# A transformer block on eight cores: prefix loads on a second queue, q, k and v in column groups, and one root for tile 0's LayerNorm

## The chip, the cores and the metric

The kernel runs on all eight NeuronCores of one Trainium2 chip, each core with its own share of the tokens and no exchange between them. The metric is device time in microseconds of the slowest core. An engine is written as in the profile: PE is TensorE (PEld its weight loads), DVE is VectorE, ACT is ScalarE, POOL is GpSimd, SP is SyncE, which here only issues DMAs.

## The reference, cut to what matters

```python
# x: 4 sequences of 2048 tokens, 256 features; all float32
qkv = x @ qkv_w.T + qkv_b                  # 48 columns: q, k, v of 16 each
wei = where(tril, q @ k.T, 0)              # causal, no softmax
out = tile(wei @ v, 16 heads)              # one head, repeated 16 times
x   = layernorm(x + out @ proj_w.T + proj_b)
...                                        # then 2 shared and 16 routed experts, top 4 by softmax,
x   = layernorm(x + shared + routed)       # 256 -> 128 -> 256 with exact gelu
```

## The kernel before, in words

A core owns 1024 tokens, half of one sequence, as two tiles of 512; a tile is four chunks of 128 tokens. The half that comes first in the sequence is also loaded by both cores of a pair as the *prefix* (two blocks of 512 tokens), because attention without softmax needs of the earlier tokens only the 16x16 sum of k times v; a core that owns the first half multiplies it by zero.

The *front* of a tile makes its first LayerNorm's output, x1. PE projects q, k, v of the tile (`project`, L575), transposes k and v to tokens (`front_tok`), multiplies k by q in each chunk (`front_scores`), projects the prefix (`prefix_kv`, L605), applies the masked scores to v (`front_within`), collects the states of k times v (`prefix_state`, `front_ds`), applies them to q (`front_across`), and multiplies by the summed projection weights (`front_proj`, L695) on top of a transposed copy of x (`residual`). Each result goes from PSUM to SBUF through ACT or DVE before PE can use it. Matrices that need float32 accuracy are split into a high and a low part (`split` on ACT, `split_low` on POOL or DVE) and multiplied three times. DVE takes mean and variance (`stats`, `moments`, `var_eps`), POOL takes the inverse root (`rstd`, L354), and x1 is written by ACT and DVE, transposed by PE (`front_x1t`) and split.

After tile 0's front comes `opening` (L790): the router of tile 0, the first experts and, between them, the end of tile 1's front. Then `tile(0)` and `tile(1)` run the 18 experts, an `up` (6 matmuls, L749) and a `down` (12 matmuls, L767) at a time.

The order is written out by hand: every engine runs its own list in order, and semaphores hold an instruction until what it reads is there. `warm` (L557) and `keep` (L562) are matmuls whose result nobody reads. In the front, `att` and `proj_at` say which PSUM bank holds which product. All loads are issued by SP, on one queue, in this order: weights of q, k, v, the two halves of tile 0's x, the two prefix blocks, projection and router weights, tile 1's x, expert weights.

Of the kernel before, what the change touches and what calls it, by code (L numbers as in the profile page):

```python
# [14 lines left out]
ALU = mybir.AluOpType  # L15
ACT = mybir.ActivationFunctionType
# [16 lines left out]
QKV = KV + HS  # L33
BLOCK = 2 * QD
NB = P // BLOCK
# [20 lines left out]
WARM = (9, 2, 4)  # L56
# [3 lines left out]
def build(nc, xt, xt_prefix, kvq, proj_rout, up_t, down_t, out):  # L60
    ctx = ExitStack()
    with ctx:
# [37 lines left out]
        b_kvq, b_pre, follows = (kvq_sb[:, KH * QKV + i:KH * QKV + i + 1] for i in range(3))  # L100
# [5 lines left out]
        q_t, kv_t = sb("q_t", [HS + 1, T]), sb("kv_t", [KV, T])  # L106
# [7 lines left out]
        neg_mean = sb("neg_mean", [P, NCH])  # L114
        before = sb("before", [HS, HS])
        state = sb("state", [HS + 1, NCH, QD])
# [19 lines left out]
        acc = [bank(f"acc{i}") for i in range(2)]  # L136
        up_ps = [bank(f"up_ps{i}") for i in range(NUP)]
        m0, m1, m2 = (bank(f"m{i}") for i in range(3))
# [5 lines left out]
        xt0_in = sem("xt0_in")  # L144
# [13 lines left out]
        neg_done, centred, x1_by_act = sem("neg_done"), sem("centred"), sem("x1_by_act")  # L158
# [8 lines left out]
        qkv_ps, tok_ps, ds_ps, scores_ps = sem("qkv_ps"), sem("tok_ps"), sem("ds_ps"), sem("scores_ps")  # L167
# [5 lines left out]
        ones_done, q_done, ohi_done = sem("ones_done"), sem("q_done"), sem("ohi_done")  # L173
# [64 lines left out]
        att = [(m0, m1, up_ps[1], m2, acc[1]), (up_ps[2], acc[1], up_ps[2], up_ps[2], acc[1])]  # L238
        QKV_PS, SCORES, TOKENS, STATES, OUT = 0, 1, 2, 3, 4
        pre_ps = (up_ps[0], up_ps[2])  # L240
        wst_ps_bank = up_ps[1]
        NST = NCH + 1

        proj_at = (((m0, 0), (acc[0], 0), (m2, 0), (up_ps[0], 0)), ((m0, 0), (acc[0], 0), (m2, 0), (acc[1], 0)))
        heads_at = [slice(c * QD, (c + 1) * QD) for c in range(NCH)]
        x1t_banks = [(m1, up_ps[1]), (m0, m2)]
        BY_ACT = (0, 1, 3)
# [12 lines left out]
        def tokens_kv(ps, part):  # L260

            return ps[:, 0:NCH * KV].rearrange("p (c f) -> p c f", c=NCH)[:, :, part * HS:(part + 1) * HS]
# [4 lines left out]

        def block_rows(ps, g, a, b):

            return ps[g * BLOCK + a:g * BLOCK + b, 0:HALF].rearrange("p (c t) -> p c t", c=NCH // NB)  # L270

        def block_tokens(buf, g):

            return buf.rearrange("p (c g t) -> p g c t", c=NCH // NB, g=NB)[:, g]

        @block.sync
        def _(sp):
# [46 lines left out]
        def _(pool):  # L324
# [11 lines left out]
            for buf, value in ((causal[:, :], 1.0), (mhalf[:, :], -0.5), (probs[:, :, :], -1.0), (chosen[:, :, :], -1.0)):  # L336
# [7 lines left out]
                               base=-HS * (QD + 1), pattern=[[0, NCH], [1, QD]], channel_multiplier=QD).then_inc(consts, 1)  # L344
# [29 lines left out]
        def _(act):  # L374
# [5 lines left out]
            def front_q(p):  # L380

                act.wait_ge(qkv_ps, p + 1)
                for g in range(NB):
                    rows = slice(g * BLOCK + KV, g * BLOCK + QKV)
                    act.activation(block_tokens(q_t[0:HS, :], g), block_rows(att[p][QKV_PS], g, KV, QKV), ACT.Identity,
                                   bias=b_kvq[rows, :]).then_inc(q_done, 1)

            def front_kv(p):

                for g in range(NB):  # L390
                    rows = slice(g * BLOCK, g * BLOCK + KV)
                    act.activation(block_tokens(kv_t[:, :], g), block_rows(att[p][QKV_PS], g, 0, KV), ACT.Identity,
                                   bias=b_kvq[rows, :]).then_inc(kv_done, 1)
# [793 lines left out]
```

## Time and profile before

| | us |
|---|---|
| median of 3 runs (lowest to highest) | 140.41 (139.38 to 141.74) |
| the profiled execution | 139.39 |
| its span on the slowest core, core 7 (all cores) | 137.7 (137.0 to 137.7) |
| PE busy on that core | 129.8 |
| DVE, ACT, POOL busy | 82.7, 69.5, 18.7 |

Time in a row is counted from the span's start. A PE product of two float32 operands shows as two records, so `x8` can be four matmuls. A `[... <-X]` behind a row is how long the engine had been idle and what ended it.

### The profile page before, as it was taken

The page shows a single profiled execution, that of the slowest core. Times are in us where ns is not written, and L with a number is a line of the kernel's source. Part 1 is how long each engine was busy: PE and PEld are TensorE (multiplying, and loading weights), DVE is VectorE, ACT ScalarE, POOL GpSimd, SP SyncE. Part 2 cuts the span into 40 slices and gives each one's busy share as a digit, 9 for nine tenths or more (in the row PEclk, how much of TensorE's full clock was granted, in tenths as well). Part 3 has the DMA queues.
Part 4 walks back from the last instruction along what each step waited for, and adds up shares of the span by engine and source line. Part 5 has one row for each costly group of instructions (what it writes and reads, how often), then busy time and mean ns, then how long its engine had stood idle before and what let it go on. Part 6 is the DMA issues. An engine that isn't in the chain of part 4 may idle for free.

```text
span 137.7 us, 2419 instructions; the slowest of 8 cores (137.0 to 137.7 us)
## 1 busy us (share of the span) xinstructions
PE 129.8 (94%) x918; PEld 113.9 (83%) x918; DVE 82.7 (60%) x203; ACT 69.5 (51%) x123; POOL 18.7 (14%) x29
## 2 busy tenths in 40 slices
PE   6999999999899999999999999999999999999920
PEld 6877776778788999888889998999889998999920
DVE  2025278898966968752955435679554544545491
ACT  4034598989946445639364543353534444353100
POOL 7000035949200000000000000022000000000040
PEclk9999999999999999999999999999999999999998
DMA  5899999500899800180001378951300000000004
GB/s 93 206 297 310 315 335 331 199 5 10 170 134 294 312 8 0 19 290 0 0 0 38 121 271 279 307 217 48 112 0 0 0 0 0 5 2 0 0 0 152
DMA packets 6363, 16.80 MB, mean 122 GB/s; under 512 B 816, under 2 KB 1840, under 8 KB 6352
## 3 DMA queue, kind: packets, MB, share of 16 engines
q1 hardware_dynamic: 6352, 16.65, 40.4%
q8 instruction: 7, 0.11, 0.3%
q14 instruction: 4, 0.03, 0.1%
HBM read 15.53 MB, written 1.11 MB: 121 GB/s over the span
## 4 chain that ended last, share of the span: by engine, by line
PE 84%; DVE 9%; ACT 2%; issue 1%; POOL 1%; DVEq 0%; POOLq 0%
PE up_ps L749 30%; PE acc L767 19%; PE m L767 17%; PE up_ps L560 4%; PE up_ps L566 2%; DVE ln_stats L904 2%; DVE x_tok L925 1%; PE m L712 1%; DVE up_lo L887 1%; PE m L579 1%; DVE pre_ln L1018 1%; POOL ln_rstd L357 1%; PE m L621 1%; ACT x1t_hi L441 1%; DVE out_tok L925 1%
## 5 line engine op out<-in xcount | busy, mean ns | idle before, releaser
L1027 DVE TENSOR_TENSOR h_lo<-h_gelu,h_hi 128x512 fp32r<-128x512 f32 x36 | 24.7, 689 | 19.5 <-ACT h_hi L473 19.3
L473 ACT ACTIVATE h_hi<-h_gelu 128x512 fp32r<-128x512 f32 x36 | 22.7, 630 | 24.6 <-DVE h_gelu L1036 16.6
L462 ACT ACTIVATE h_gelu<-up_ps 128x512 f32<-128x512 f32 x36 | 21.2, 593 | 21.0 <-PE up_ps L749 20.1
L1036 DVE TENSOR_TENSOR h_gelu<-h_gelu,gates 128x512 f32<-128x512 f32 x32 | 22.0, 689 | 14.5 <-ACT h_gelu L462 13.5
L749 PE MATMUL up_ps<-x1t_hi,up_hi 128*128 128x512 f32 x72 | 28.7, 399 | 0.0
L749 PE MATMUL up_ps<-x1t_hi,up_lo 128*128 128x512 f32 x72 | 28.4, 395 | 0.0
L749 PE MATMUL up_ps<-x1t_lo,up_hi 128*128 128x512 f32 x72 | 22.4, 392 | 0.0
L357 POOL TENSOR_TENSOR ln_rstd<-ln_var_eps,mhalf 128x2 f32<-128x2 f32 (+2 forms) x8 | 6.2, 792 | 111.8 <-DVE ln_var_eps L914 111.8
L767 PE MATMUL acc<-dn_hi,h_hi 128*128 128x256 f32 x72 | 20.4, 283 | 0.5 <-DVE x_tok L925 0.5
L767 PE MATMUL m<-dn_hi,h_lo 128*128 128x256 f32 x72 | 20.4, 283 | 0.0
L767 PE MATMUL m<-dn_lo,h_hi 128*128 128x256 f32 x72 | 20.4, 283 | 0.0
L767 PE MATMUL acc<-dn_lo,h_hi 128*128 128x256 f32 x72 | 20.4, 283 | 0.0
L767 PE MATMUL acc<-dn_hi,h_lo 128*128 128x256 f32 x72 | 20.4, 283 | 0.0
L767 PE MATMUL m<-dn_hi,h_hi 128*128 128x256 f32 x72 | 20.3, 282 | 0.0
L749 PEld LDWEIGHTS up_ps<-x1t_lo,up_hi 128*128 128x128 f32 x72 | 13.4, 188 | 3.1
L749 PEld LDWEIGHTS up_ps<-x1t_hi,up_hi 128*128 128x128 f32 x72 | 13.6, 189 | 2.1 <-POOL up_lo L351 0.2
L749 PEld LDWEIGHTS up_ps<-x1t_hi,up_lo 128*128 128x128 f32 x72 | 13.6, 189 | 1.9
L767 PEld LDWEIGHTS acc<-dn_hi,h_hi 128*128 128x128 f32 x72 | 13.7, 191 | 1.4 <-issue 0.9
L767 PEld LDWEIGHTS m<-dn_hi,h_hi 128*128 128x128 f32 x72 | 13.8, 191 | 0.7
L767 PEld LDWEIGHTS m<-dn_lo,h_hi 128*128 128x128 f32 x72 | 13.8, 191 | 0.6
L767 PEld LDWEIGHTS acc<-dn_lo,h_hi 128*128 128x128 f32 x72 | 13.7, 191 | 0.5
L767 PEld LDWEIGHTS m<-dn_hi,h_lo 128*128 128x128 f32 x72 | 13.8, 191 | 0.0
(164 smaller groups left out, 159.8 us busy)
## 6 DMA issues: line engine op xcount, KB each, us to landing
gates<-gate_dram SPq DMA_DIRECT2D x16, 512.0 KB, 9.2
gates<-up_t SPq DMA_DIRECT2D x5, 384.0 KB, 12.4
gates<-down_t SPq DMA_DIRECT2D x5, 384.0 KB, 13.0
x_t<-xt SPq DMA_DIRECT2D x4, 256.0 KB, 6.5
x_tok<-xt_prefix SPq DMA_DIRECT2D x2, 512.0 KB, 6.7
out<-out_tok SPq DMA_DIRECT2D x3, 256.0 KB, 2.6
h_gelu<-up_t SPq DMA_DIRECT2D x1, 384.0 KB, 8.9
h_gelu<-down_t SPq DMA_DIRECT2D x1, 384.0 KB, 9.4
```

What stands on the lines that cost most here:

```text
L357: pool.tensor_tensor(ln.rstd[:, a:b], ln.var_eps[:, a:b], mhalf[:, a:b], ALU.pow)\
L441: act.activation(x1t_hi[:, p, h, :], ps[:, :], ACT.Copy).then_inc(x1hi_done, 1)
L462: act.activation(h_gelu[:, (NE * t + u) % NHG, :], up_ps[u % NUP][:, :], ACT.Gelu).then_inc(gelu_done, 1)
L473: act.activation(h_hi[:, u % RING, :], h_gelu[:, g % NHG, :], ACT.Copy).then_inc(hi_done, 1)
L560: pe.matmul(ps[:, 0:P], of, of, start=True, stop=True)
L566: pe.matmul(ps[:, :], h_hi[:, RING - 1, 0:P], h_hi[:, RING - 1, :], start=True, stop=True)
L749: mm = pe.matmul(up_ps[u % NUP][:, :], w[:, u, h, :], x1t[:, t, h, :], start=n == h == 0 and w is up_hi, stop=n == 1 and h == KH - 1)
L767: mm = pe.matmul(summed_up(t, c), a[:, u % RING, tokens[c]], b[:, u, :], start=u == n == place == 0, stop=u == NE - 1 and n == 2 and last)
L904: dve.bn_stats(ln.stats[:, c, :], sums(c)).then_inc(ln.stats_done, 1)
L925: dve.tensor_scalar(dst[:, c, :], sums(c), ln.moments[:, c, 0:1], ln.rstd[:, c:c + 1], ALU.subtract, ALU.mult).then_inc(ln.done, 1)
L1027: dve.tensor_tensor(h_lo[:, u % RING, :], h_gelu[:, (NE * t + u) % NHG, :], h_hi[:, u % RING, :].bitcast(F32), ALU.subtract).then_inc(lo_d ...
L1036: dve.tensor_tensor(held, held, gates[:, r, :], ALU.mult)\
```

## The change

The two prefix loads move from SP's queue to ACT's, as ACT's first instructions. The projection of q, k, v of a tile, before 48 columns wide for two chunks at a time, becomes two products of 32 columns (k and v, then q padded to 32), each with the four chunks in four column groups, into two banks; its copy out of PSUM is one instruction of 128x128 in place of two of 32x256 or 16x256. The transpose of k and v becomes one of 128x128. The four score products read k and q from four row groups of 32 and write four banks (tile 0) or twice two banks (tile 1). The state is laid out so that `front_across` is one matmul. For tile 0's LayerNorm the pairs of chunks and their two roots become four chunks and one root; ACT's centre and scale (two passes) become one pass with an offset that DVE forms after the root; DVE writes two chunks instead of one. `front_proj(0)` moves ahead of tile 1's projection, `front_across(1)` into `opening`, POOL's first `split_low` ahead of the root, and the `warm` and `keep` counts change.

```diff
-WARM = (9, 2, 4)
+WARM = 12
...
 # SP
-            for n, half in enumerate((xt0_in, xt_in[0])):
-                sp.dma_start(x_t[:, 0, n], xt[0, n]).then_inc(half, 16)
-            for i in range(NT):
-                sp.dma_start(pre_t[:, i, :, :], xt_prefix[i]).then_inc(pre_in[i], 16)
+            for n in range(NB):
+                sp.dma_start(x_t[:, 0, n], xt[0, n]).then_inc(xt_in[0], 16)
...
 # POOL
-            for a, b in PAIRS:
-                rstd(ln1, 0, a, b)
-            for c, k in BY_POOL[:3]:
+            split_low(*BY_POOL[0])
+            rstd(ln1, 0, 0, NCH)
+            for c, k in BY_POOL[1:3]:
                 split_low(c, k)
...
 # ACT
+            for i in range(NT):
+                act.dma_start(pre_t[:, i, :, :], xt_prefix[i]).then_inc(pre_in[i], 16)
             act.wait_ge(v_zeros, 1)
...
+            def front_state(p):
+                act.wait_ge(ds_ps, p + 1)
+                wait(act, ot_ps, p)
+                ps = att[p][STATES][0:HS, 0:NST * HS].rearrange("p (c f) -> p c f", c=NST)
+                for c in range(NCH):
+                    act.activation(state[c * QD:c * QD + HS, c, 0:HS], ps[:, c, :], ACT.Copy).then_inc(state_done, 1)
+                if p == 0:
+                    act.activation(before[:, :], ps[:, NCH, :], ACT.Copy).then_inc(before_done, 1)
+
+            def act_x1(c):
+                act.wait_ge(offset_done, 1)
+                act.activation(x1_tok[:, 0, c, :], projected(0, c), ACT.Identity, bias=offset[:, c:c + 1],
+                               scale=ln1.rstd[:, c:c + 1]).then_inc(x1_by_act, 1)
...
             front_o(0)
             split(0, 0)
+            front_kv(1)
             front_q(1)
-            front_kv(1)
-            centre(0)
...
-            scale(3)
+            front_tok(1)
+            front_state(1)
+            for c in BY_ACT:
+                act_x1(c)
             front_x1(0)
...
 # PE
+            def project(p, ps, part):
                 for h in range(KH):
-                    for g in range(NB):
-                        mm = pe.matmul(att[p][QKV_PS][g * BLOCK:g * BLOCK + QKV, c * P:(c + 1) * P], w_kvq[:, h, 0:QKV],
-                                       x_block(p, h, c * NB + g), start=h == 0, stop=h == KH - 1)
+                    for c in range(NCH):
+                        mm = pe.matmul(ps[heads_at[c], 0:P], w_kvq[:, h, part * QD:(part + 1) * QD], x_block(p, h, c),
+                                       start=h == 0, stop=h == KH - 1)
...
+                def product(ps, place, c):
+                    rows = slice(c * QD, c * QD + HS)
+                    return pe.matmul(ps[:, place * P:(place + 1) * P], kv_t[rows, :], q_t[rows, :], start=True, stop=True)
+                if p == 0:
+                    for c in range(NCH):
+                        mm = product(in_quad[c], 0, c)
...
                 up_part(0, 0, 0)
+                front_across(1)
                 pe.wait_ge(rt_split, 1)
...
             residual(0, (2, 3))
+            front_across(0)
+            front_proj(0)
             front_qkv(1)
-            front_proj(0)
-            keep(6, up_ps[1])
             front_tok(1)
+            keep(1, up_ps[1])
             front_scores(1)
+            front_ds(1)
+            pe.wait_ge(q_done, 2)
+            keep(4, m1)
             front_x1t(0, (0, 1))
...
 # DVE
-            for i in range(2):
-                front_moments(0, i)
-                negate_means(i)
-            front_tok(1)
+            dve.wait_ge(proj_ps, 1)
+            stats(ln1, 0, NCH, lambda c: projected(0, c))
+            moments(ln1, 0, 0, NCH)
+            var_eps(ln1, 0, 0, NCH)
+            front_mask(1)
             dve.wait_ge(ln1.rstd_done, NCH)
-            dve.tensor_scalar(x1_tok[:, 0, 2, :], projected(0, 2), ln1.moments[:, 2, 0:1], ln1.rstd[:, 2:3],
-                              ALU.subtract, ALU.mult).then_inc(ln1.done, 1)
-            front_mask(1)
-            front_state(1)
+            a, b = BY_ACT[0], BY_ACT[-1] + 1
+            dve.scalar_tensor_tensor(offset[:, a:b], ln1.moments[:, a:b, 0], -1.0, ln1.rstd[:, a:b], ALU.mult, ALU.mult)\
+                .then_inc(offset_done, 1)
+            normalise(ln1, 0, *PAIRS[1], lambda c: projected(0, c), x1_tok[:, 0])
```

PE at the start, before: `v_tok` are the warm-up's zeros, `x_t` tile 0's x, `x_tok` the buffer that first holds the prefix.

```order
L579 MATMUL m<-x_t,kvq_sb 48x128 [waits xt0_in,kvq_in]
L579 MATMUL m<-x_t,kvq_sb 48x128 x3
L560 MATMUL up_ps<-v_tok 128x128 x2
L579 MATMUL m<-x_t,kvq_sb 48x128 [waits xt_in0]
L579 MATMUL m<-x_t,kvq_sb 48x128 x3
L566 MATMUL up_ps<-h_hi 128x512 [waits still]
L566 MATMUL up_ps<-h_hi 128x512 x3
L602 MATMUL up_ps<-ident,kv_t 128x32 [waits kv_done,consts]
L602 MATMUL up_ps<-ident,kv_t 128x32 x3
L656 MATMUL m<-q_t,kv_t 128x128 [waits kv_done,q_done]
```

The same place in the change:

```order
L547 MATMUL up_ps<-v_tok 128x128 x11
L566 MATMUL acc<-x_t,kvq_sb 32x128 [waits xt_in0,kvq_in,consts]
L566 MATMUL acc<-x_t,kvq_sb 32x128 x7
L566 MATMUL up_ps<-x_t,kvq_sb 32x128 x8
L553 MATMUL quad<-h_hi 128x512 [waits still]
L584 MATMUL acc<-ident,kv_t 128x128 [waits kv_done]
L639 MATMUL quad<-q_t,kv_t 128x128 [waits kv_done,q_done]
```

Nothing of x is projected until both halves have landed (`xt_in0` now counts both); k and v are ready before q.

POOL, from its last constant on, before (`up_lo<-h_gelu` is the low part of the first expert weights):

```order
L326 MEMSET h_hi 128x512
L357 TENSOR_TENSOR ln_rstd<-ln_var_eps,mhalf 128x2 [waits ln1_var_done] x2
L351 TENSOR_TENSOR up_lo<-h_gelu,up_hi 128x768 [waits chunk_hi_done]
L351 TENSOR_TENSOR dn_lo<-h_gelu,dn_hi 128x768 [waits chunk_hi_done]
L351 TENSOR_TENSOR dn_lo<-gates,dn_hi 128x768 [waits chunk_hi_done]
```

and in the change:

```order
L319 MEMSET h_hi 128x512
L344 TENSOR_TENSOR up_lo<-h_gelu,up_hi 128x768 [waits chunk_hi_done]
L350 TENSOR_TENSOR ln_rstd<-ln_var_eps,mhalf 128x4 [waits ln1_var_done]
L344 TENSOR_TENSOR dn_lo<-h_gelu,dn_hi 128x768 [waits chunk_hi_done]
L344 TENSOR_TENSOR dn_lo<-gates,dn_hi 128x768 [waits chunk_hi_done]
```

The one root now stands behind a split that waits for expert weights.

## Rows read from the trace of the kernel before

**Rows 1.** Head of the profile's page.

```profile
span 137.7 us, 2419 instructions; the slowest of 8 cores (137.0 to 137.7 us)
```

**Rows 2.** The chain that ended last: start us, us, engine, output, line, count.

```profile
1.12 4.21 PE up_ps L560 x18
5.33 1.03 PE m L579 x8
...
7.43 0.57 PE m L579 x8
...
9.59 0.97 PE m L656 x8
10.56 1.01 PE up_ps L609 x32
...
15.87 1.01 PE up_ps L579 x16
...
17.44 1.59 PE up_ps L566 x6
...
24.84 1.80 DVE up_lo L887
...
30.00 1.00 DVE ln_stats L904 x3
...
126.02 3.97 PE m L767 x33
```

**Rows 3.** Loads: SP's issues in time, issues with us to landing, stretches' last column GB/s.

```profile
1.24 0.89 SPq L305 DMA_DIRECT2D x_t<-xt  x2
2.17 0.90 SPq L307 DMA_DIRECT2D x_tok<-xt_prefix  x2
...
5.14 0.45 SPq L280 DMA_DIRECT2D h_gelu<-up_t  x1
...
x_t<-xt SPq DMA_DIRECT2D x1, 256.0 KB, 5.1
x_tok<-xt_prefix SPq DMA_DIRECT2D x2, 512.0 KB, 6.7
h_gelu<-up_t SPq DMA_DIRECT2D x1, 384.0 KB, 8.9
...
1.00:5.00 4.00, 3.88 (x18) 3.88 (x18) 0.85 (x4) 1.29 (x2) 2.31 (x12) 1.00 0.71 99
5.00:8.00 3.00, 3.00 (x23) 2.08 (x22) 0.00 (x0) 0.00 (x0) 0.00 (x0) 1.00 0.97 333
```

**Rows 4.** Core 4, line L609 (prefix projection): PE's idle time ahead of it.

```profile
  DMA x_tok<-xt_prefix: 0.2, 1
```

**Rows 5.** Timeline, copies of 128x128 out of PSUM: start us, us, instruction.

```profile
11.26 0.83 ACT L404 ACTIVATE pre_kv_t<-up_ps,b_kept,kvq_sb 128x128 f32<-128x128 f32 x2 [1.30 <-PE up_ps L609]
...
15.66 0.29 DVE L962 TENSOR_TENSOR o_lo<-acc,o_hi 128x128 fp32r<-128x128 f32 x1 [0.29 <-ACT o_hi L435]
```

**Rows 6.** Timeline, from tile 0's LayerNorm to the first expert matmul.

```profile
18.89 0.47 ACT L417 ACTIVATE x_tok<-m,neg_mean 128x256 f32<-128x256 f32 x1
...
20.11 0.70 POOL L357 TENSOR_TENSOR ln_rstd<-ln_var_eps,mhalf 128x2 f32<-128x2 f32 x1 [0.50 <-DVE ln_var_eps L914]
...
20.78 1.82 POOL L351 TENSOR_TENSOR up_lo<-h_gelu,up_hi 128x768 fp32r<-128x768 f32 x1
...
22.09 0.60 ACT L441 ACTIVATE x1t_hi<-m 128x512 fp32r<-128x512 f32 x1 [0.58 <-PE m L712]
...
22.81 0.19 PEld L749 LDWEIGHTS up_ps<-x1t_hi,up_hi 128*128 128x128 f32 x1 [0.20 <-POOL up_lo L351]
```

**Rows 7.** Timeline, the opening: router's copy, tile 1's root, first down matmul.

```profile
25.42 0.58 ACT L445 ACTIVATE lg_t<-m 64x512 f32<-64x512 f32 x1
...
32.09 1.31 POOL L357 TENSOR_TENSOR ln_rstd<-ln_var_eps,mhalf 128x4 f32<-128x4 f32 x1 [0.17 <-DVE ln_var_eps L914]
...
35.49 0.36 PE L767 MATMUL acc<-dn_hi,h_hi 128*128 128x256 f32 x1 [0.47 <-DVE x_tok L925]
```

More of the change, by code:

```diff
@@ L32 @@
 KV = 2 * HS
-QKV = KV + HS
-BLOCK = 2 * QD
-NB = P // BLOCK
+QKV = 2 * QD
+NB = 2
 NSH, NRT, TOPK = 2, 16, 4
@@ L99, in build @@
         w_kvq = kvq_sb[:, 0:KH * QKV].rearrange("p (k m) -> p k m", k=KH)
-        b_kvq, b_pre, follows = (kvq_sb[:, KH * QKV + i:KH * QKV + i + 1] for i in range(3))
+        b_kv, b_q, follows = (kvq_sb[:, KH * QKV + i:KH * QKV + i + 1] for i in range(3))
         w_hi, w_lo = (sb(n, [P, C], F32R) for n in ("w_hi", "w_lo"))
         lg_t = sb("lg_t", [LG, T])
-        q_t, kv_t = sb("q_t", [HS + 1, T]), sb("kv_t", [KV, T])
+        q_t, kv_t = sb("q_t", [P, P]), sb("kv_t", [P, P])
         k_tok, v_tok = sb("k_tok", [P, NCH, HS]), sb("v_tok", [P, NT, NCH, QD])
@@ L113, in build @@
         b_kept = sb("b_kept", [P, 1])
-        neg_mean = sb("neg_mean", [P, NCH])
+        offset = sb("offset", [P, NCH])
         before = sb("before", [HS, HS])
-        state = sb("state", [HS + 1, NCH, QD])
+        state = sb("state", [P, NCH, QD])
         o_hi, o_lo = (sb(n, [P, P], F32R) for n in ("o_hi", "o_lo"))
@@ L640, in front_ds @@
                 if p > 0:
-                    pe.matmul(ps[0:HS, 0:HS], k_tok[:, 0, :], v_tok[:, p, 0, HS:2 * HS], start=True, stop=False)
+                    pe.wait_ge(before_done, 1)
+                    pe.matmul(ps[0:HS, 0:NST * HS], ident[0:HS, 0:HS], before[:, :].unsqueeze(1).to_broadcast([HS, NST, HS]),
+                              start=True, stop=False)
                 for c in range(NCH):
@@ L705, in front_x1t @@
                 if p == 0:
-                    pe.wait_ge(wst_split, 1)
+                    pe.wait_ge(q_done, 2)
+                    wait(pe, masked, 4 if chunks[0] else 0)
                 else:
@@ L710, in front_x1t @@
                     x1_ready(p, c)
-                    for h, ps in enumerate(x1t_banks[p]):
-                        mm = pe.transpose(ps[:, tokens[c]], x1_tok[:, p, c, widths[h]], ident[:, :])
-                        if c == NCH - 1:
-                            mm.then_inc(x1t_ps, 1)
+                    i = c // 2
+                    for h in range(KH):
+                        mm = pe.transpose(two_halves(x1t_banks[p][i])[:, h, tokens[c % 2]], x1_tok[:, p, c, widths[h]], ident[:, :])
+                    if c % 2:
+                        mm.then_inc(x1t_ps, 1)
             def lgt_part(p, n):
@@ L833, in _ @@
             pe.wait_ge(v_zeros, 1)
-            warm(WARM[0], up_ps[2], v_tok[:, 0].rearrange("p c j -> p (c j)"))
+            warm(WARM, up_ps[2], v_tok[:, 0].rearrange("p c j -> p (c j)"))
+            pe.wait_ge(consts, FIRST_CONSTS)
+            pe.wait_ge(kvq_in, 16)
             front_qkv(0)
-            keep(WARM[2], up_ps[2])
-            pe.wait_ge(consts, FIRST_CONSTS)
+            keep(1, m0)
             front_tok(0)
             front_scores(0)
-            for i in range(NT):
-                prefix_kv(i)
+            prefix_kv(0)
+            prefix_kv(1)
             front_within(0)
             prefix_tok(0)
+            residual(0, (0,))
             prefix_tok(1)
+            residual(0, (1,))
             prefix_state(0)
@@ L1161 @@
     kvq_w, kvq_b = (np.roll(np.asarray(a), -HS, axis=0) for a in (L0_attn_qkv_w, L0_attn_qkv_b))
-    block_b = np.zeros((P,), np.float32)
-    for g in range(NB):
-        block_b[g * BLOCK:g * BLOCK + QKV] = kvq_b
+    pad = QKV - KV - HS
+    kvq_w = np.concatenate([kvq_w, np.zeros((pad, C), np.float32)])
+    ones = np.concatenate([[1.0], np.zeros((pad - 1,))])
     repeated = {
@@ L1175 @@
         own = np.ascontiguousarray(x[seq, half * SHARE:(half + 1) * SHARE])
-        columns = np.stack([block_b, np.tile(kvq_b[:KV], NCH), np.full((P,), half)], axis=1)
+        columns = np.stack([np.tile(kvq_b[:KV], NCH), np.tile(np.concatenate([kvq_b[KV:], ones]), NCH),
+                            np.full((P,), half)], axis=1)
         in_maps.append({"xt": tiles_t(own, HALF).reshape(NT, NB, P, KH, HALF), "xt_prefix": tiles_t(x[seq, :PRE], T),
```

218 lines of the change are left out of this document (83 added, 135 removed).

## The prediction

> **What bounds the kernel now.** The head of the page comes first: 137.7 us of span on core 7 [rows 1], in an execution of 139.39, so 1.7 lies outside the span. Then the chain of waits [rows 2]. From 35.49 to the last matmul at 130.0 (126.02 + 3.97) the chain is expert matmuls on PE, one behind the other; the change leaves all of them, and what comes after, as they are. So only the time at which the first `down` starts can move the end. It starts at 35.49, after 0.47 us of waiting for DVE's x1 of tile 1 [rows 7]; the chain behind that wait runs back over DVE's router steps and statistics, DVE's up_lo at 24.84, ACT's copies at 22.09 and, before these, PE's own front [rows 2, 6]. I cut this stretch at three points of PE: t0, where the last projection of tile 0 starts (7.43); T, where the prefix projection ends (10.56 + 1.01 = 11.57); U, the first expert matmul (22.81, [rows 6]). What arrives late at U is late at 35.49, since everything between is a chain.
>
> **The change, from t0 to T.** Before, 11.57 - 7.43 = 4.14 us. After:
> - k, v and q are 16 matmuls of 32 columns in four column groups. That is the shape and number of the prefix projection, 1.01 us (L609, [rows 2]). k and v are done after half of it, and their copy and transpose hide beside q; if that cover failed, 0.4 for the copy would be exposed.
> - q's copy on ACT, 128x128 with a per-partition operand: 0.42 (0.83 for two, [rows 5]). With 0.1 ahead and 0.1 behind for the semaphores, 0.6.
> - Four score products. Their row groups are new. Bounds: one after the other they took 0.97 (L656, [rows 2]); if they overlap as the column groups do (1.01 / 16 each), 0.25. I take 0.35, since they read four separate groups of rows and write four banks.
> - The prefix projection, 1.01. The masks on DVE lie beside it, as before.
>
> Sum 1.01 + 0.6 + 0.35 + 1.01 = 3.0, which saves 1.14 (bounds 0.5 and 1.2).
>
> **t0 itself.** Twelve warm-up matmuls at the present pace (4.21 for nine, [rows 2]) run from 1.12 to 6.73; t0 cannot come before that, and not before x has landed. Now its second half lands 5.1 us after an issue at 1.7, so at 6.8 [rows 3]. In the change the two prefix blocks, 1 MB, are issued by ACT at about the time at which SP issues the q, k, v weights and x (0.56 MB). What that costs x the trace does not show, since all loads share one queue. One end: nothing, t0 = 6.73. Other end: everything ends together. By 5.0 us the queue has moved 4 x 99 = 396 KB, and then moves 333 KB a us [rows 3], so 1585 KB are through at 8.6; x's last byte is through at 5.5 by the same count and x landed 1.3 later, so t0 = 9.9. Between them, with equal bytes to each queue: 1122 KB at 7.2, t0 = 8.5, less up to 1.0 if a second queue fills the thin stretch before 5.0, which moves 99 against 333 GB/s. I take that filled value, t0 = 7.5, because in the thin stretch the engines wait for data rather than carry it.
>
> Against this choice: the Trainium skill (DMA: Bandwidth & Descriptors, section "Issuing engines are not separate DMA queues") says that DMAs issued from several engines run on the same 16 DMA engines and interleave, so that a second issuer saves only issue time. By that rule x would wait for a share of the prefix, and the time would be that of the first rival below; no row here shows two queues at once.
>
> With t0 = 7.5, T = 10.5. The second prefix block must be there by 10.0: the two land 6.7 us after their issue now, some 9.1 in the mean [rows 3], and earlier when issued at 0.8. That wait is real elsewhere: on core 4 PE already idles 0.2 for it [rows 4]. On core 7 it is covered by PE's own work and moving it saves nothing by itself.
>
> SP issues the rest 0.9 us earlier, but behind the same bytes: I cost it at nothing. ACT's two issues (0.9 for two, [rows 3]) push its table load back; ACT has no other work before q, five us later.
>
> **From T to U.** Before, 22.81 - 11.57 = 11.24. After:
> - `front_proj(0)` no longer stands behind tile 1's projection. The split of o ended at 15.95 [rows 5], that projection at 16.88 and `front_proj` at 17.44 [rows 2]: it can start 0.9 earlier, and I take off 0.8, as ACT now makes four small state copies in place of one.
> - One root. Tile 1 already does it so: from its last three statistics at 30.00 [rows 2] to the end of the root at 33.40 [rows 7] 3.4 us, with the fourth 3.7. Tile 0's two roots end at 20.81 [rows 6], 3.37 after `front_proj`. I take 3.5: +0.15.
> - Now all of x1 follows the root. Before, from the root's end to U, 2.0 us [rows 6]. After: offset 0.2, two passes of 128x256 on ACT 0.5 and 0.4 (L417, [rows 6]), transposes of two chunks 0.4, `front_within(1)` and four transposes 0.85, half of a 0.60 copy with its start 0.4, semaphores 0.25: 3.0, so +1.0. DVE's two chunks run beside ACT's.
> - POOL's up_lo, 1.82, which ended U's wait [rows 6], moves ahead of the root. Its weights land at 5.14 + 8.9 = 14.0 [rows 3], ACT wants them at T + 3.9 = 14.4 and splits in 0.84; POOL is through at 17.1, and the root is wanted at 15.55 + 2.2 = 17.75. It costs nothing while the weights are in by 14.7; behind a late chunk stand the root, x1 and all of `opening`.
>
> Sum +0.35; U = 10.5 + 11.6 = 22.1.
>
> **From U on.** `front_across(1)` now follows four expert matmuls, and ACT's copy of its result waits 0.35 for it with three more copies queued behind, the last of them the router's at 25.42 [rows 7]. +0.4. DVE's up_lo (24.84, [rows 2]) is through 0.35 ahead of the router's sums, so it does not add. The three copies in place of two for tile 1's x1 lie beside `down` matmuls, with over 3 us to spare.
>
> **Sum.** 139.39 + (7.5 - 7.43) - 1.14 + 0.35 + 0.4 = 139.07, or 139.39 + t0 - 7.82. The profiled execution equals the lowest of the three runs; their median is 1.0 higher. A median of the changed kernel lies somewhere in such a spread, so I add half: **139.6**, no change. About 2%, 2.8 us, is what a measurement of this kernel can tell from none.
>
> **Rivals.**
> - *x comes late* (the slower side). Place: PE's wait for both halves of x ahead of the first projection. Price: a us for each us of t0, and from t0 = 7.82 the kernel is slower than before. With both queues ending together, t0 = 8.9 to 9.9: 140.5 to 141.5. For: 1 MB is put beside 0.56 MB on a queue that is full from 5.0 on; both halves are now needed before any work. Against: the thin stretch. 0.27.
> - *x is not held up at all*: t0 = 6.73, 138.3, provided the prefix is in by 9.2. For: x is the smaller load and its issue is as early as before. 0.22.
> - *The root waits for weights*: up to 1 us from a chunk that lands at 15.7, 140.1. 0.05.
> - *PE's clock stays low.* The same four matmuls took 1.03 at 5.33 and 0.57 at 7.43 [rows 2], after six us of unbroken warm-up. The change may idle PE from 6.73 to t0, and it has five `keep` matmuls in place of six later on. If the front ran at the lower of the two levels, its 6 us of PE work would grow by up to 4.8: over 142.2. 0.06.
> - *More is gained than the sum knows*, over 2%: 0.04; no row has room for it in the front but PE's idle moments.
>
> My forecast keeps 0.36. The range 138.0 to 141.7 takes in the first two rivals with the spread of the runs and leaves the last two out. Faster by over 2% 0.04, slower by over 2% 0.08 (the clock, and a late x on top of the spread), within 2% 0.88.
>
> **What the profile of the changed kernel would show.** t0: the start of the column-grouped projection and what it waited for; it decides the sign. Score products of 0.35 together, not 0.97. `front_proj(0)` right behind the split of o. One root, with ACT and DVE on x1 behind it, and U about 11.6 after T. ACT waiting for `front_across(1)`. First `down` near 35.2. I am wrong if t0 is beyond 8, or if any of these steps is off by more than half a us.

## The result and the profile after

The changed kernel took 147.55 us (median of 4 runs, 146.80 to 148.26), the kernel before 141.07 beside it on the same chip. The ratio is 1.0546, with a 95% interval of 1.0432 to 1.0660: slower by some 5.5%, where 139.6 and no change were forecast, and outside the range of 138.0 to 141.7. (Here and below a ratio compares undisturbed runs of both kernels on one chip; medians from different chips are not compared, since those of the kernel before alone reach from 139.5 to 141.3.) The profiled execution took 147.31.

Head of the page and its line on the chain's shares by engine; they answer to [rows 1].

```profile
span 145.6 us, 2437 instructions; the slowest of 8 cores (141.2 to 145.6 us)
...
PE 76%; DVE 8%; DMA 6%; ACT 4%; issue 2%; POOL 1%; SPq 1%; DVEq 0%; POOLq 0%
```

A DMA has 6% of the chain. In the kernel before it had none:

```profile
PE 84%; DVE 9%; ACT 2%; issue 1%; POOL 1%; DVEq 0%; POOLq 0%
```

The chain of waits says which one, and what follows it on core 0 (start us, us, engine, output, line, count), against [rows 2].

```profile
1.71 9.31 DMA x_t<-xt
11.02 0.14 issue
11.16 1.08 PE acc L566 x16
12.24 0.85 PE up_ps L566 x16
...
14.03 0.74 PE quad L639 x8
14.77 1.87 PE up_ps L590 x32
...
18.54 1.18 PE m L602 x8
...
22.65 0.63 PE quad L689 x9
...
30.36 1.17 PE quad L740 x4
```

```profile
core 0: us, PE busy (x) PEld busy (x) DVE busy (x) ACT busy (x) POOL busy (x), PEclk, DMA share, GB/s
5.00:8.00 3.00, 1.39 (x8) 1.19 (x7) 0.16 (x1) 0.00 (x0) 0.00 (x0) 1.00 0.82 259
8.00:11.00 3.00, 0.00 (x0) 0.00 (x0) 0.00 (x0) 0.00 (x0) 0.00 (x0) 0.74 0.97 304
11.00:14.00 3.00, 2.84 (x38) 1.97 (x38) 0.35 (x1) 0.37 (x1) 0.00 (x0) 0.50 0.97 281
14.00:17.00 3.00, 3.00 (x50) 2.26 (x49) 1.93 (x5) 1.09 (x4) 0.00 (x0) 0.50 0.98 310
17.00:20.00 3.00, 3.00 (x28) 2.67 (x25) 0.00 (x0) 0.84 (x4) 0.00 (x0) 0.56 0.97 337
20.00:23.00 3.00, 2.26 (x28) 1.70 (x26) 0.69 (x2) 2.13 (x8) 0.00 (x0) 1.00 1.00 333
```

PE does nothing from 8 to 11 us; the clock falls to its lower level in that stretch and stays there until 19.7, through the whole of tile 0's attention. In the kernel before the same stretches have 1.00, with PE busy:

```profile
8.00:11.00 3.00, 2.96 (x37) 2.33 (x40) 1.28 (x3) 1.27 (x4) 0.00 (x0) 1.00 1.04 279
11.00:14.00 3.00, 2.94 (x58) 2.13 (x46) 1.71 (x5) 1.51 (x5) 0.00 (x0) 1.00 0.96 326
```

From 5 to 8 us the core moved 259 GB/s, where [rows 3] have 333: the second queue did not add bandwidth there.

The loads of the first microseconds: issues with KB each and the median us to landing, from core 0, against [rows 3].

```profile
x_tok<-xt_prefix ACTq DMA_DIRECT2D x2, 512.0 KB, 7.8
x_t<-xt SPq DMA_DIRECT2D x2, 256.0 KB, 8.6
kvq_sb<-kvq SPq DMA_DIRECT2D x1, 65.5 KB, 5.2
```

x's second half takes 9.31 (the chain) where it took 5.1 in [rows 3], the small weights of k, v, q 5.2 (2.1 before). The prefix, issued 1.4 us earlier, takes longer too, 7.8 for 6.7.

Last, first `down` on PE, which answers to the last of [rows 7].

```profile
43.51 0.36 PE L758 MATMUL quad<-dn_hi,h_hi 128*128 128x256 f32 x1 [0.45 <-DVE x_tok L915]
```

It is 8.02 later than 35.49, and the span is 7.9 longer: from the first `down` to the end 102.1 us after, 102.2 before. All of the loss lies ahead of `down`, where the prediction looked for the effect, with the sign turned.

### The profile page after: what moved, and what is told of

It is laid out like the page before. It is cut to its first block, busy times and chain, and to the rows that moved or that the text cites. A ratio compares the mean times of both kernels' runs of the same rounds, so it can differ in the third digit from the quotient of the medians.

```text
span 145.6 us, 2437 instructions; the slowest of 8 cores (141.2 to 145.6 us)
## 1 busy us (share of the span) xinstructions
PE 131.1 (90%) x930; PEld 115.0 (79%) x930; DVE 80.5 (55%) x197; ACT 68.2 (47%) x127; POOL 17.9 (12%) x28
## 3 DMA queue, kind: packets, MB, share of 16 engines
q10 hardware_dynamic: 288, 1.05, 2.4%
## 4 chain that ended last, share of the span: by engine, by line
PE 76%; DVE 8%; DMA 6%; ACT 4%; issue 2%; POOL 1%; SPq 1%; DVEq 0%; POOLq 0%
PE quad L758 22%; PE up_ps L740 19%; PE quad L740 10%; PE acc L758 9%; DMA x_t<-xt 6%; PE m L758 4%; DVE ln_stats L899 2%; DVE x_tok L915 1%; PE up_ps L590 1%; PE m L602 1%; PE up_ps L566 1%; ACT state L402 1%; DVE pre_ln L986 1%; POOL ln_rstd L350 1%; PE acc L566 1%
## 5 line engine op out<-in xcount | busy, mean ns | idle before, releaser
L758 PE MATMUL quad<-dn_hi,h_hi 128*128 128x256 f32 x90 | 25.4, 282 | 0.4 <-DVE x_tok L915 0.4
L758 PE MATMUL quad<-dn_hi,h_lo 128*128 128x256 f32 x90 | 25.5, 283 | 0.0
L758 PE MATMUL quad<-dn_lo,h_hi 128*128 128x256 f32 x90 | 25.4, 283 | 0.0
L450 ACT ACTIVATE h_gelu<-up_ps 128x512 f32<-128x512 f32 x24 | 14.2, 594 | 13.1 <-PE up_ps L740 11.4
L740 PE MATMUL up_ps<-x1t_hi,up_hi 128*128 128x512 f32 x48 | 19.0, 396 | 0.0
L758 PEld LDWEIGHTS quad<-dn_hi,h_hi 128*128 128x128 f32 x90 | 17.1, 190 | 2.0 <-issue 0.8
L758 PEld LDWEIGHTS quad<-dn_lo,h_hi 128*128 128x128 f32 x90 | 17.1, 191 | 1.0
L758 PEld LDWEIGHTS quad<-dn_hi,h_lo 128*128 128x128 f32 x90 | 17.1, 191 | 0.0
L758 PE MATMUL acc<-dn_lo,h_hi 128*128 128x256 f32 x36 | 10.2, 283 | 0.0
L758 PE MATMUL acc<-dn_hi,h_hi 128*128 128x256 f32 x36 | 10.2, 283 | 0.0
L758 PE MATMUL acc<-dn_hi,h_lo 128*128 128x256 f32 x36 | 10.2, 283 | 0.0
```

The source lines that it names most:

```text
L450: act.activation(h_gelu[:, (NE * t + u) % NHG, :], up_ps[u % NUP][:, :], ACT.Gelu).then_inc(gelu_done, 1)
L740: mm = pe.matmul(up_ps[u % NUP][:, :], w[:, u, h, :], x1t[:, t, h, :], start=n == h == 0 and w is up_hi, stop=n == 1 and h == KH - 1)
L758: mm = pe.matmul(summed_up(t, c), a[:, u % RING, tokens[c]], b[:, u, :], start=u == n == place == 0, stop=u == NE - 1 and n == 2 and last)
```

## The experiments

The theory at the start: x waits for the prefix on the second queue (t0 3.73 late); PE idles, its clock falls and the front runs long; the rest of the change is worth about what was forecast. The main rival: the column groups or the new order themselves are slow. Later the question became how two queues share the DMA engines.

**e1_sp_prefix: the changed kernel with the prefix back on SyncE's queue, behind x.**

```diff
+            for i in range(NT):
+                sp.dma_start(pre_t[:, i, :, :], xt_prefix[i]).then_inc(pre_in[i], 16)
...
-            for i in range(NT):
-                act.dma_start(pre_t[:, i, :, :], xt_prefix[i]).then_inc(pre_in[i], 16)
```

> The changed kernel with one part undone: the two prefix loads are issued by SP again, behind the two halves of x. Theory (all of the loss comes from the second queue: x lands 4 us later, PE idles in front of it, and its clock falls to the lower level): x's second half lands before 7.2, PE is granted the full clock through the front, t0 is 6.7 to 7.5, T follows 3.0 later, and the time is 138.3 to 139.1, at or a little below the kernel before. Rival (the rest of the change costs time by itself: one root with all of x1 behind it, fewer keep matmuls): the time stays above 142, with U more than 13 us after T or with a clock that falls in the front although x came early.

Measured: 141.84 against 140.01, ratio 1.0122 (1.0077 to 1.0168). x landed at 6.0 to 6.4 on all cores and t0 was 6.1 to 6.5. So the queue made most of the loss; but what is left of the change is no gain, it is 1.2% slower than the kernel before. Two rows say where the gain between t0 and T went (PE's waits, core 0, 5 to 15 us: total, times, longest).

```profile
PE up_ps L590 <- DMA x_tok<-xt_prefix: 1.5, 2, 1.3
PE acc L566 <- DMA x_t<-xt: 0.8, 1, 0.8
```

TensorE is through sooner and waits for the second prefix block, which lands at 9.9 to 10.6. On this core the clock then fell from 10.8 to 14.2 us, and its first `down` came at 38.06, on the others at 36.1 to 36.8.

**e2_act_prefix: the kernel before with only the prefix moved to ScalarE's queue** (the move of e1, the other way round).

> The kernel before with one part of the change: the two prefix loads are issued by ACT, on its own queue, ahead of everything else. Theory (second queue): x's second half lands at 9 to 11 instead of 6.8, PE idles for it, the clock falls, and the time is 143 to 147, most of the change's loss. Rival (the rest of the change): within 1.5 of the kernel before, 138 to 142.

Measured: 144.89 in the one run that may be compared, against 140.01 (all four: 144.89 to 147.93). x landed at 8.6 to 10.9, and PE waited for it (core 0: total, times, longest):

```profile
PE m L579 <- DMA x_t<-xt: 3.5, 1, 3.5
```

The move alone, with none of the other edits, cost 4.9 us in that run, most of the 6.5 that the whole change cost; a single run gives no interval.

**e3_warm32: the changed kernel with 32 warm-up matmuls instead of 12.**

```diff
-WARM = 12
+WARM = 32
```

> The changed kernel with 32 warm-up matmuls in place of 12, so that PE is busy until x lands at 9 to 11. It separates the two halves of the theory. If the clock falls because PE idles ahead of x, it now stays at the full level, T follows t0 by 3.0 in place of 5.5, and the time is 142 to 143.5: what is left is x's lateness, some 3.3. If lateness alone made the loss, the time stays at 147. If the clock falls for another reason (the sparser PE work of the changed front), it falls after t0 again and the time is over 145.

Measured: 144.47, ratio 1.0326 (1.0262 to 1.0390). That is 1.0 above the end of what was expected. x was as late as in the changed kernel (t0 9.9 to 11.5), yet no core's clock fell. The same stretches on core 0:

```profile
5.00:8.00 3.00, 3.00 (x24) 3.00 (x24) 0.16 (x1) 0.00 (x0) 0.00 (x0) 1.00 0.96 269
8.00:11.00 3.00, 2.85 (x26) 2.65 (x24) 0.00 (x0) 0.00 (x0) 0.00 (x0) 1.00 0.91 280
11.00:14.00 3.00, 2.50 (x58) 1.87 (x62) 0.58 (x2) 0.70 (x3) 0.00 (x0) 1.00 0.97 296
```

and of its chain t0 and the prefix matmuls at their old price, with the first `down` from the timeline below:

```profile
11.50 0.64 PE acc L566 x16
...
13.63 1.01 PE up_ps L590 x32
```

```profile
40.20 0.36 PE L758 MATMUL quad<-dn_hi,h_hi 128*128 128x256 f32 x1 [0.47 <-DVE x_tok L915]
```

From t0 to the first `down` 28.70 here, 32.35 in the changed kernel: on core 0 the low clock cost 3.65. (On all eight cores: 28.7 here, 30.0 to 32.4 in the changed kernel.) Before the change that stretch was 28.06, so the rest of the change costs 0.64 net. The loss of 8.02 is then 3.73 (x late) + 3.65 (clock) + 0.64.

**e4_after_kvq: the changed kernel, ScalarE issues the prefix only when the weights of k, v, q have landed.**

```diff
+            act.wait_ge(kvq_in, 16)
             for i in range(NT):
                 act.dma_start(pre_t[:, i, :, :], xt_prefix[i]).then_inc(pre_in[i], 16)
```

> The changed kernel in which ACT waits for the q, k, v weights to land before it issues the two prefix loads: the second queue stays, its start moves from 0.8 to some 3 us. If x is late because its packets share the DMA engines with the prefix's from the first moment, x has a lead of 2 us now and its second half lands at 7 to 8.5, and the time is 139 to 141. If the loss came from anything else about ACT issuing (its table load being pushed back, say), the time stays near 147.

Measured: 147.26, ratio 1.0534 (1.0476 to 1.0593); the expectation failed. x came in time (5.9 to 6.2), but the first prefix block now landed at 10.3 to 12.9 and the second at 12.8 to 15.7, between SyncE's loads of the projection and of tile 1, and PE waited for that. On core 0 (waits):

```profile
PE up_ps L591 <- DMA x_tok<-xt_prefix: 3.0, 2, 1.6
```

So a later start alone does not help: the prefix landed behind what SyncE had issued by then (more on this below the table of landings).

**e5_x1_first: e1 with two places of the order put back**, the first on ScalarE, the second on TensorE, where `front_across` leaves `opening`.

```diff
             front_tok(1)
-            front_state(1)
             for c in BY_ACT:
                 act_x1(c)
+            front_state(1)
...
                 up_part(0, 0, 0)
-                front_across(1)
...
+            front_across(1)
             opening()
```

> The changed kernel with the prefix on SyncE's queue again (as in e1) and with two places of its order put back: ScalarE normalises chunks 0 and 1 of x1 ahead of tile 1's four state copies instead of behind them, and TensorE runs the `across` product of tile 1 ahead of the first expert's products instead of between them. Theory: the missed step of the prediction is the stretch from tile 0's root to the first expert product, 3.88 us in e3 and e1 where I had 3.0, because the two pieces of x1 stood behind 0.76 us of state copies, which in turn waited for TensorE. With the order changed the stretch falls to about 3.2, from the prefix projection's end to the first expert product to 11.7 (12.4 in e1), and from there to the logits' copy from 3.07 to 2.6. Time some 1.0 us below e1: 140.6 to 141.0 by e1's median of 141.84. Rival (another chain, VectorE's normalisation of chunks 2 and 3 or TensorE's 1.2 us of filler, ends at the same time): the first stretch stays within 0.2 of 3.88 and only the logits gain, 141.4.

Measured: 139.70 against 139.60, ratio 0.9999 (0.9962 to 1.0036). From the root to the first expert product 3.32 (3.88 in e1 and e3), from the prefix to there 11.83 (12.4), from there to the logits' copy 2.38 (3.07): the theory, with 3.2, 11.7 and 2.6 expected. By the ratios the time fell by 1.7 us, where 1.0 was expected; that e1's core 0 was at the low clock and no core of e5 is part of it. ScalarE in the changed kernel, and below it in e5 (timeline: start us, us, instruction, idle before):

```profile
26.55 0.77 ACT L402 ACTIVATE state<-up_ps 16x16 f32<-16x16 f32 x4 [1.51 <-PE up_ps L627]
27.34 1.02 ACT L409 ACTIVATE x_tok<-quad,offset,ln_rstd 128x256 f32<-128x256 f32 x2
```

```profile
19.95 1.02 ACT L411 ACTIVATE x_tok<-quad,offset,ln_rstd 128x256 f32<-128x256 f32 x2 [1.74 <-DVE offset L1056]
20.87 0.75 ACT L404 ACTIVATE state<-up_ps 16x16 f32<-16x16 f32 x4
```

In the first, four state copies of tile 1 run while x1 of tile 0, whose root ended at 26.49, waits behind them; in the second x1 starts with its offset.

**e6_x1_keep: e5 with four products on zeros between the two prefix projections.**

```diff
             prefix_kv(0)
+            keep(4, up_ps[2])
             prefix_kv(1)
```

> e5 with four 512-column products on zeros between the two prefix projections, where TensorE waits for the second prefix block. Theory: in e1 core 0 was granted half of the clock from 10.8 to 14.2 us after TensorE had idled for that block, and was 1.4 to 1.8 us later than the other cores at the first expert product; the filler lies in the wait (0.7 to 1.3 us long on the cores of e1) and costs up to 0.3 where the block is there early. No core shows half clock before the end, the slowest core comes to the others: 0.5 to 1.3 us below e5, 139.5 to 140.3. Rival (the clock does not hang on the idle stretch there): a core falls to half clock again and the time is e5's or 0.2 more.

Measured: 139.93, ratio 1.0017 (0.9985 to 1.0048). No core fell, but none had in e5, so this tells nothing of the clock; with the filler the prefix projection ended at 11.2 to 11.9 on seven cores (13.7 on the eighth), without it at 10.7 to 11.1.

**e7_two_roots: e6 with two roots in tile 0's LayerNorm again** (statistics, moments and root for chunks 0 and 1, then for 2 and 3; the offset behind the first).

> e6 with two roots in tile 0's LayerNorm again, chunks 0 and 1 ahead of 2 and 3, and the offset of chunks 0 and 1 right behind the first. Theory: one root for all four chunks makes the first x1 pieces wait for all the statistics; with two, chunks 0 and 1 start at about 2.5 us behind tile 0's projection instead of 3.25, and from the projection's end to the first expert product 6.4 falls to 5.6 to 5.8 (5.4 before the change): 0.6 to 0.8 us below e6, 138.8 to 139.6, level with the kernel before or 0.5 below it. Rival (one root costs only what the prediction put down, 0.15): e6's time within 0.2.

Measured: 139.73, ratio 1.0014 (0.9995 to 1.0033). From the prefix's end to the first expert product 11.61 instead of 11.83: 0.22 gained, the rival's 0.15 rather than the theory's 0.6 to 0.8. The single root was not what hurt.

**e8_x_4k: the changed kernel, x of tile 0 in one transfer with 4096 bytes a partition.**

```diff
-            for n in range(NB):
-                sp.dma_start(x_t[:, 0, n], xt[0, n]).then_inc(xt_in[0], 16)
+            sp.dma_start(x_t[:, 0], xt[0]).then_inc(xt_in[0], 16)
...
```

> The changed kernel as it is, prefix on ScalarE's queue, but tile 0 of x laid out so that it comes in one transfer with 4096 bytes for each partition, as the prefix has, instead of two with 2048 each. In the packet records of the changed kernel both queues move about one packet each in turn from 5 to 8 us (135 packets of 2048 bytes of x, 122 of 4096 of the prefix), so the prefix takes two thirds of the bytes. Theory (the queues are served packet by packet in turn): with packets of one size x gets half, and its last piece lands 2 to 3 us earlier, at 7.5 to 9 (11.0 in the changed kernel's slowest core), the prefix as late as now or up to 1 us later; time 144.5 to 146.5. Rival (the queues share bytes, or x waits behind what the other queue holds): x lands at 9 to 11 again and the time stays at 147 to 148.

Measured: 146.03, ratio 1.0494 (1.0435 to 1.0553). The packets did come one for one, as the theory had it, and x still landed at 8.3 to 10.9 (8.9 to 11.3 in the changed kernel): within the theory's 7.5 to 9 on four cores, as late as the rival's 9 to 11 on the others. The time is in the theory's range. Packets and MB by queue (q1 SyncE's, q10 ScalarE's), core 0, 5 to 8 us, in the changed kernel and below it in e8:

```profile
q10 hardware_dynamic: 131, 0.50, 48.5%
q1 hardware_dynamic: 151, 0.28, 33.2%
```

```profile
q1 hardware_dynamic: 107, 0.42, 48.8%
q10 hardware_dynamic: 109, 0.40, 45.6%
```

**e9_two_roots_x1: e7 without the filler.**

> e7 without the filler between the two prefix projections, so: the changed kernel with the prefix back on SyncE's queue, its order at the two places put back, and two roots. Theory: e6's filler cost about 0.2 (139.93 against e5's 139.7) and two roots gave 0.2 (from the prefix projection's end to the first expert product 11.61 in e7, 11.83 in e5 and e6), so 139.4 to 139.6, within 0.2 of the kernel before. The end of the prefix projection, 10.7 to 11.1 us, hangs on the second prefix block (landed 9.97 to 10.45 in e5), so the 1.0 us that the projections of q, k and v give has nowhere to go. Rival (without the filler a core's clock falls, as in e1): a core at half clock behind 10 us and a time over 140.5.

Measured: 141.18 against 141.15, ratio 0.9956 (0.9916 to 0.9995), the best of all and within half a per cent of the kernel before; its runs spread from 139.37 to 142.34. On seven cores the prefix projection ended at 10.9 to 11.5, a little later than expected; core 7, which waited for a prefix block until 11.11, was at the low clock from 12.1 to 15.5 and about 2 us later at its first `down`. So both theory and rival were seen, on different cores.

**e10_prefix_1k: the changed kernel with the prefix in packets of 1024 bytes.** The data of a block are laid out as four runs a partition; the two transfers stay.

> The changed kernel as it is, prefix on ScalarE's queue, but each prefix block is laid out in DRAM so that it comes in packets of 1024 bytes instead of 4096 (four times as many; the bytes are the same). Theory (the two queues are served about one packet each in turn, whatever a packet's size): while SyncE's queue sends the 128 packets of the weights of k, v, q (524 bytes each) and the 256 of x (2048), the prefix sends 384 of its 1024, 0.39 MB instead of nearly all of its 1.05. x has landed when about 1.0 MB has moved instead of 1.6: at 7 to 8.5 us (8.98 to 11.3 in the changed kernel), and the prefix, which then shares with packets of 2048 to 3072 bytes, comes at 12.5 to 15 instead of 8.5 to 10.9. TensorE then waits for the prefix, its clock falls there, and the time is 145 to 149. Rival (bytes are shared, or the queue that started first is served first): x lands at 9 to 11 and the prefix ahead of it, as in the changed kernel.

Measured: 148.86, ratio 1.0563 (1.0498 to 1.0627). The theory fell: x landed at 10.6 to 12.9. Core 0, 2 to 8 us, in the changed kernel and below it in e10:

```profile
q10 hardware_dynamic: 257, 0.98, 55.2%
q1 hardware_dynamic: 301, 0.36, 25.4%
```

```profile
q10 hardware_dynamic: 965, 0.97, 55.9%
q1 hardware_dynamic: 314, 0.44, 25.6%
```

Four times the packets, the same bytes: on this core the size of a packet does not set the share.

**e11_swapped: the changed kernel with the loads of the two queues exchanged** (ScalarE issues the weights of k, v, q and x, SyncE the prefix and all the rest).

> The changed kernel with the two queues' loads exchanged: ScalarE issues the weights of k, v, q and the two halves of x of tile 0, SyncE the two prefix blocks and everything behind them. It asks what decided that x came last. Theory A (the queue that holds more bytes is not preferred; what SyncE issues stands behind what ScalarE issues): x, now on ScalarE's queue, lands at 5 to 7 us and the prefix behind it at 9 to 11; TensorE starts at 6 to 7.5 and the time is 139.5 to 142. Theory B (the prefix's transfers take the larger share whichever queue they are on): x lands at 8.5 to 11.5 again, the prefix at 8 to 11, and the time is 145 to 149.

Measured: 148.61, ratio 1.0518 (1.0491 to 1.0545). Theory A fell, x landed at 10.9 to 12.8. It is not the queue that decides which load comes last.

**e12_x_on_both: e9 with x and the prefix each spread over both queues.**

```diff
+            sp.dma_start(x_t[:, 0, 0], xt[0, 0]).then_inc(xt_in[0], 16)
+            sp.dma_start(pre_t[:, 0, :, :], xt_prefix[0]).then_inc(pre_in[0], 16)
...
+            act.dma_start(x_t[:, 0, 1], xt[0, 1]).then_inc(xt_in[0], 16)
+            act.dma_start(pre_t[:, 1, :, :], xt_prefix[1]).then_inc(pre_in[1], 16)
```

> e9 (prefix on SyncE's queue, x1 ahead of the state copies, two roots) with the loads spread over both queues so that both begin with x: SyncE issues the weights of k, v, q, the first half of x and the first prefix block, ScalarE the second half of x and the second prefix block. Theory (a second queue harms only through what it puts beside x; the engines carry the same bytes in all): x lands by 6.0 to 7.5, both prefix blocks by 10 to 10.8, the prefix projection ends at 10.7 to 11.5 and the time is e9's within 0.5 us. If the second queue also fills the thin stretch ahead of 5 us (99 GB/s before, 141 in the changed kernel), the prefix lands up to 1 us earlier and the time falls by as much, to 0.5 to 1 us below the kernel before. Rival (the second queue itself costs: its first packets come late, or SyncE's later loads get ahead of the second prefix block as in e4): the second block lands at 11 to 14 and the time is 1 to 4 us above e9.

Measured: 142.64 against 141.30, ratio 1.0088 (1.0063 to 1.0112). ScalarE's half of x landed at 3.6 to 4.3, SyncE's only at 7.9 to 8.2, and the prefix no earlier than on one queue (10.1 to 11.5). Five cores fell to the low clock. The theory fell: x's second half was late, and the time is in the rival's range (by the ratios 1.9 us above e9). But it is not the rival's way either, since its second prefix block at 11 to 14 was seen on one core only. The second queue costs even where both begin with x.

**e13_prefix_eight: e10 with each block as four transfers.**

```diff
-                act.dma_start(pre_t[:, i, :, :], xt_prefix[i]).then_inc(pre_in[i], 16)
+                for j in range(4):
+                    act.dma_start(pre_t[:, i, j // 2, j % 2 * HALF:(j % 2 + 1) * HALF], xt_prefix[i, j])\
+                        .then_inc(pre_in[i], 16)
...
```

> The changed kernel with the prefix still on ScalarE's queue and in packets of 1024 bytes, as in e10, but each block as four transfers of 128 KB in place of one of 512. In all the kernels with two queues so far the loads land in turn, one transfer from each queue: the weights of k, v, q, the first prefix block, the first half of x, the second block, the second half of x; with one transfer for x (e8) the same; with the queues exchanged (e11) the same; so x, third in its queue, waits for both blocks. Theory (the queues take turns transfer by transfer, whatever the bytes in one): only three eighths of the prefix, 0.39 MB, stand ahead of the second half of x, which lands at 6.5 to 8.5 us on every core, 2 to 4 us earlier than e10's 10.6 to 12.9; the other five transfers then take turns with SyncE's projection weights, x of tile 1 and the experts' weights, and the last lands at 13 to 16. The time stays bad for that reason: 144.5 to 149. Rival (the shares go by bytes, or by how much a queue holds): x lands with the end of the prefix again, at 10 to 13.

Measured: 150.72, ratio 1.0811 (1.0750 to 1.0872). With the same packets and bytes as e10, x landed at 8.1 to 8.9 on all cores, 1.9 to 4.8 earlier than in e10 core by core; the theory gave 6.5 to 8.5, which four cores miss by up to 0.4. The time is over the 144.5 to 149 that was expected. PE's waits on core 0, in e10 and below it in e13:

```profile
PE acc L566 <- DMA x_t<-xt: 4.1, 1, 4.1
```

```profile
PE up_ps L592 <- DMA x_tok<-xt_prefix: 5.4, 1, 5.4
PE acc L568 <- DMA x_t<-xt: 2.0, 1, 2.0
```

The rival (x with the prefix's end, at 10 to 13) is refuted. The last prefix piece came at 17.5 on core 0, later than expected; it was issued only at 5.26, and landed right behind SyncE's load issued at 5.10 (17.33).

The landings on core 0 (us, from the completions of the transfers in the traces), in their order, with P for a prefix transfer:

| kernel | landings |
|---|---|
| before (one queue) | weights 2.70, x 5.44, x 6.20, P 8.14, P 9.98 |
| changed | weights 6.00, P 7.22, x 9.05, P 10.52, x 11.02 |
| e8, x in one | weights 5.43, P 6.64, x 10.46, P 10.77 |
| e10, P in small packets | weights 2.95, P 4.63, x 6.61, P 10.43, x 10.62 |
| e11, queues exchanged | P 5.08, weights 5.24, P 8.01, x 8.19, projection 10.60, x 10.90 |
| e12, x on both | weights 3.33, x 3.57, x 8.15, P 8.47, P 10.12 |
| e13, P in eight | weights 3.82, P 3.98, x 6.13, P 6.43, P 8.26, x 8.35 |

Each row with two queues reads, in pairs, as one transfer of each queue, whatever their bytes. But the two engines also issue in pairs, at 0.81, 1.24 and 1.71 us in the changed kernel, so the same rows read as the order of issue over both queues. No run was made to tell these two readings apart. e13 does not: its third prefix piece was issued with x's second half, at 1.72, and the others later. e4 speaks for the order of issue. On its core 6 ScalarE issued the two blocks at 3.32 and 3.73. By turns the first, at the head of its queue, would have come in behind the transfer then under way. It landed at 12.72, behind all six that SyncE had issued by then, the last of them at 10.51, and the second block at 15.74, behind the next one, 13.94. Over the nine kernels with two queues there are 1123 pairs of transfers, one from each queue, issued in the first 4.5 us and more than 0.1 us apart; 1100 landed in the order of their issue.

Of the 23 others 12 are in e10: on six of its cores x's second half landed up to 1.05 us ahead of the second block, unlike core 0 in the table. Even so 1022 or more of the prefix's 1024 packets had moved by then on every core, where in e13 it was 465 to 546.

In the changed kernel x's second half was issued behind both blocks: all 1.64 MB (0.07 of weights, 0.52 of x, 1.05 of prefix) have moved when it lands, and on core 0 some 0.6 MB of what SyncE issued behind it as well.

## Why the prediction was wrong, point by point

- **Where the time is decided.** Held: from the first `down` on nothing changed (102.1 and 102.2 us).
- **t0, the step that failed.** The text took 7.5, between bounds of 6.73 and 9.9; it was 9.0 to 11.4, beyond the upper bound on four cores of eight. Two readings were wrong. The thin stretch ahead of 5.0 us was taken for room that a second queue would fill: on core 0 it filled a little (141 GB/s from 1 to 5 us, 110 before), and from 5 to 8 us more was lost than that (259 for 332). And "equal bytes to each queue" gave x half of the engines, where all 1.05 MB of prefix moved ahead of its last 0.26 MB. The upper bound counted x, the prefix and the small weights alone; on the four cores beyond it 2.1 to 2.4 MB had moved when x landed. The Trainium skill (DMA: Bandwidth & Descriptors, section "Issuing engines are not separate DMA queues") was cited against the choice and overruled: its interleaving is what the traces show, with x at 11.02 instead of 6.20 and no more bytes in all. The same page of the Trainium skill (section "Queues, rings and completion order") states that a DMA engine goes round the queues that have work, a whole packet of some 9 to 17 descriptors at a time. The start agrees with that: in the changed kernel, where a block has 8 rows for each of the 16 engines, the weights, first in their queue, landed when 101 to 140 packets of the prefix had moved, about one block's 128; in e10, with 32 rows, when 161 to 309 had (10 to 19 for each engine), short of one block's 512. The landings of e4 are not explained by it: on core 6 the prefix came behind six transfers of the other queue.
- **The clock.** It stood as a rival of its own at 0.06, with its price ("up to 4.8") near the 3.65 measured. What failed is that it was counted as independent of a late x, though the text itself named PE's idling from 6.73 to t0. PE with nothing to do until x lands is what lowers the clock, as e3 shows by taking it away, so the two were one case: x late by 2 to 4 with the clock behind it, 144 to 147, and not the 140.5 to 141.5 that the first rival had.
- **From t0 to T.** Right in size: 3.14 at full clock (e3, 3.14 to 3.15 on all cores) for a forecast of 3.0, though the four score products took 0.50 for 0.35 (0.97 before). But only e3 could use it. With x in time the second prefix block ends the stretch (e1, e5), a wait that the text named on core 4 [rows 4] and then gave up to the earlier issue of the prefix.
- **From T to U.** 12.42 at full clock for 11.6. `front_proj` 0.53 earlier for 0.8: tile 0's four state copies and one more, 0.20 apart, stand ahead of it. The root took 3.20 for 3.5, and POOL's split ahead of it cost nothing. **x1 after the root 3.88 for 3.0** is the term that was mis-sized: the sum left out the four state copies of tile 1, 0.77, which the new order puts ahead of x1 on ScalarE; e5 gives 0.56 of it back. That one term turned a gain of the rest of the change into the 0.64 of loss.
- **From U on.** +0.48 for +0.4. The cause is read from e5, which moved the `across` product and the state copies back together: there the stretch to the logits is 2.38, less than the 2.59 before.
- **The sum.** 139.39 + 3.73 + 3.65 + 0.64 = 147.4 for a profiled 147.31. The text had said what would make it wrong: t0 beyond 8.

What stays open: why the engines move so little ahead of 5 us with one queue or two (110 and 141 GB/s from 1 to 5 us on core 0), and by what rule the engines serve two queues. That loads land in the order of issue fits nearly all landings, e4's prefix too, whose first packets came 3 to 4.4 us after its issue; but no run here issued the prefix on ScalarE's queue right behind x, which would put it to the test.

## What to carry to other kernels

A second queue is not a second set of DMA engines: before moving a load to it, list what either queue has been given by that time and assume that what is issued earlier, on whichever queue, lands earlier, however large it is: 1 MB of prefix issued at 0.81 and 1.24 us went ahead of the half of x issued at 1.71. Issue the load that the first work waits for ahead of every large one. Where a step makes TensorE wait early, price the wait and the clock that follows as one case, and put filler there first: 32 warm-up matmuls instead of 12 gave back 2% here.

## What the runs showed that was not expected

- Two queues land their transfers in pairs, and nearly all in the order of issue, whatever the bytes in a transfer (the table; e4, e8, e13; e10 with exceptions).
- Two queues moved no more than one: 1.34 MB from 2 to 8 us on core 0 after the change, 1.42 before.
- The clock fell on cores whose TensorE had waited, and on some cores of the same run only: in e1 on core 0, in e9 on core 7.
- Four 16x16 copies on ScalarE are 0.77 us, 0.20 apart, longer than one and a half passes of 128x256 (0.47 each, [rows 6]).
